# 48 of 392 indirect gathers done in the first stage, through a DRAM buffer in edge order

### What is the reference?

```python
h0 = maximum(layernorm(x, axis=-1), 0)
h = (h0 - mean(h0, 0)) * rsqrt(var(h0, 0) + EPS) * gamma + beta      # statistics over all nodes
a_in = segment_sum((h @ W_in + b_in)[src] * iw[:, None], dst, N)
a_out = segment_sum((h @ W_out + b_out)[dst] * ow[:, None], src, N)
xi = concatenate((a_in, a_out), 1) @ W_x2i + b_x2i                   # 512 wide
hh = h @ W_h2h                                                       # 512 wide
i_i, i_n = split(xi, 2, axis=1); h_i, h_n = split(hh, 2, axis=1)
gate, new = sigmoid(i_i + h_i), tanh(i_n + h_n)
out = x + new + gate * (h - new)
```

### Which lines change?

For tiles 4, 8, ..., 192, in the direction IN, the gather is no longer issued in the edge stage. The last 48 of the 96 clears alternate with these 48 gathers, which write into the eight gather slots; four at a time are stored to a new DRAM buffer, `early_rows`. GpSimd waits for all of these stores before its first gather of the edge stage. SyncE loads each of the 48 tiles (128 KB) from that buffer into its slot when the slot was read. VectorE's wait for a tile in slot 0 is split over the two sources. The loop of clears is unrolled.

```diff
+    EARLY = 4
+    early = [(t, IN) for t in range(SLOTS, TILES, SLOTS)]
+    early_rows = nc.dram_tensor("early_rows", [len(early) // EARLY, P, EARLY, D], F32).ap()
...
+        early_slots = pres_flat[:, GATHERED:NEW].rearrange("p (k f) -> p k f", k=2 * EARLY)
...
             sp.wait_ge(h_ready, GROUPS)
+            for k in range(2):
+                sp.wait_ge(early_stored[k], 16 * len(range(k, len(early) // EARLY, 2)))
+            for k, (t, d) in enumerate(early):
+                before(sp, g_ready, t, SLOTS)
+                sp.dma_start(xg[d][t % SLOTS], early_rows[k // EARLY, :, k % EARLY, :]).then_inc(early_in, 16)
             sp.wait_ge(spare_used, 1)
...
-            with pool.Fori(1, CLEARS // CLEARS_AHEAD) as i:
-                for k in range(CLEARS_AHEAD):
-                    pool.wait_ge(pre_cleared[k], i * 16)
-                    pool.dma_start(pre_by_p[:, bass.ds((i * CLEARS_AHEAD + k) * (CLEAR * H2), CLEAR * H2)],
-                                   zeros).then_inc(pre_cleared[k], 16)
+            def clear(n):
+                pool.wait_ge(pre_cleared[n % CLEARS_AHEAD], n // CLEARS_AHEAD * 16)
+                pool.dma_start(pre_by_p[:, n * CLEAR * H2:(n + 1) * CLEAR * H2], zeros).then_inc(pre_cleared[n % CLEARS_AHEAD], 16)
+
+            def gather_early(k):
+                t, d = early[k]
+                batch = k // EARLY
+                if k % EARLY == 0 and batch >= 2:
+                    pool.wait_ge(early_stored[batch % 2], batch // 2 * 16)
+                nc.gpsimd.indirect_dma_start(
+                    out=early_slots[:, k % (2 * EARLY), :], out_offset=None, in_=x,
+                    in_offset=bass.IndirectOffsetOnAxis(ap=gather_cols[:, t, d:d + 1], axis=0)).then_inc(early_gathered[batch % 2], 16)
+
+            def store_early(batch):
+                half = batch % 2
+                pool.wait_ge(early_gathered[half], (batch // 2 + 1) * EARLY * 16)
+                pool.dma_start(flat(early_rows[batch]), flat(early_slots[:, half * EARLY:(half + 1) * EARLY, :])).then_inc(early_stored[half], 16)
+
+            first = CLEARS - len(early)
+            for n in range(CLEARS_AHEAD, first):
+                clear(n)
+            pool.wait_ge(edge_tables, 1)
+            for k in range(len(early)):
+                clear(first + k)
+                gather_early(k)
+                if k >= EARLY and k % EARLY == EARLY - 1:
+                    store_early(k // EARLY - 1)
+            store_early(len(early) // EARLY - 1)
...
-            pool.wait_ge(edge_tables, 1)
+            for k in range(2):
+                pool.wait_ge(early_stored[k], 16 * len(range(k, len(early) // EARLY, 2)))
             for t in range(GATHERS_AHEAD):
                 for d in range(2):
-                    gather(t, d)
+                    if (t, d) not in early:
+                        gather(t, d)
             for t in range(TILES):
                 for d in range(2):
                     scatter(t, d)
-                    if t + GATHERS_AHEAD < TILES:
+                    if t + GATHERS_AHEAD < TILES and (t + GATHERS_AHEAD, d) not in early:
                         gather(t + GATHERS_AHEAD, d)
...
             def spread_of(t, turn, b):
-                dve.wait_ge(gathered[b], turn * 32 + 32)
+                if b == 0:
+                    dve.wait_ge(gathered[b], turn * 16 + 32)
+                    if not is_first(t):
+                        dve.wait_ge(early_in, turn * 16)
+                else:
+                    dve.wait_ge(gathered[b], turn * 32 + 32)
```

More of the change, by code:

```diff
@@ L84, in build @@
     pre_by_p = pre.rearrange("(p r) f -> p (r f)", p=P)
+    EARLY = 4
+    early = [(t, IN) for t in range(SLOTS, TILES, SLOTS)]
+    early_rows = nc.dram_tensor("early_rows", [len(early) // EARLY, P, EARLY, D], F32).ap()
+    assert len(early) % EARLY == 0
     x_full = x[0:FULL * GROUP, :].rearrange("(g p r) f -> p g (r f)", p=P, r=ROWS)
@@ L232, in build @@
             "scaled_ready weight_hi_ready weight_lo_ready halved_ready vec_saved spare_used")
+        early_gathered = [sem(f"early_gathered_{k}") for k in range(2)]
+        early_in = sem("early_in")
+        early_stored = [sem(f"early_stored_{k}") for k in range(2)]
         gathered = [sem(f"gathered_{b}") for b in range(SLOTS)]
```

### What does the profiler show before the change?

How to read it: one execution, slowest core, us unless ns; L and a number is a source line. 1 busy time by engine, 2 the same in 40 slices (tenths; PEclk the granted TensorE clock), 3 DMA queues, 4 the chain that set the end, 5 groups by cost and what they waited for, 6 DMA issues and landing times.

```text
span 2448.0 us, 43529 instructions
## 1 busy us (share of the span) xinstructions
PE 2183.4 (89%) x10237; PEld 1676.0 (68%) x10237; DVE 2167.8 (89%) x7509; ACT 1551.6 (63%) x3058; POOL 1804.4 (74%) x1496
## 2 busy tenths in 40 slices
PE   3555554899999999999999999997999999999998
PEld 2444443577777777777777777775888888888886
DVE  3888887899999999999999999994999999999998
ACT  1666664566666666666666666665666666666665
POOL 3111112488888888888888888886999999999999
PEclk8555555999999999999999999999999999999999
DMA  8999996477777777777777778777777777777776
GB/s 330 398 398 400 403 399 251 101 125 124 123 124 124 124 123 124 124 124 123 123 125 124 123 123 125 123 124 137 247 284 278 275 278 279 283 282 280 276 275 228
DMA packets 147618, 516.21 MB, mean 211 GB/s; under 512 B 20844, under 2 KB 21624, under 8 KB 122616
## 3 DMA queue, kind: packets, MB, share of 16 engines
q0 software_dynamic: 90336, 259.32, 50.8%
q1 hardware_dynamic: 57240, 256.43, 29.2%
HBM read 258.68 MB, written 256.98 MB: 211 GB/s over the span
## 4 chain that ended last, share of the span: by engine, by line
DMA 36%; POOL 30%; issue 14%; DVE 13%; ACT 4%; PE 2%; SPq 1%; POOLq 0%; DVEq 0%; ACTq 0%
DMA pre_gates<-pres,rows_u 27%; POOL hs L481 10%; POOL hs L476 10%; DMA xs<-in_x 8%; POOL pres L444 6%; POOL pre_gates L458 2%; ACT hs L512 2%; DVE ln_stats L724 2%; POOL g L487 2%; DVE e_stats L805 1%; DVE out_lo L792 1%; DVE in_lo L787 1%; DVE junk L831 1%; ACT gT_hi L596 1%; DVE gT_lo L783 1%
## 5 line engine op out<-in xcount | busy, mean ns | idle before, releaser
L458 POOL DMA_INDIRECT pre_gates<-pres,rows_u x392 | 620.4, 1583 | 141.1 <-issue 115.9
L444 POOL DMA_INDIRECT pres<-in_x,gather_cols x392 | 385.4, 983 | 161.0 <-DMA pre_gates<-pres,rows_u 97.8
L512 ACT ACTIVATE hs<-xs,ln_b,ln_r 128x256 f32<-128x256 f32 (+1 forms) x782 | 416.1, 592 | 73.5 <-DMA xs<-in_x 73.5
L994 PE MATMUL psum<-ident,hs 128*128 128x128 f32 (+1 forms) x782 | 191.4, 426 | 179.8 <-ACT hs L512 179.7
L1026 PE MATMUL psum<-M_hi,gT_hi 128*128 128x512 f32 x784 | 326.8, 417 | 0.0
L1026 PE MATMUL psum<-Wh_hi,gT_hi 128*128 128x512 f32 (+1 forms) x782 | 311.3, 398 | 0.0
L1028 PE MATMUL psum<-M_hi,gT_lo 128*128 128x512 f32 x784 | 310.6, 396 | 0.0
L1027 PE MATMUL psum<-M_lo,gT_hi 128*128 128x512 f32 x784 | 309.6, 395 | 0.0
L1027 PE MATMUL psum<-Wh_lo,gT_hi 128*128 128x512 f32 (+1 forms) x782 | 309.6, 396 | 0.0
L1028 PE MATMUL psum<-Wh_hi,gT_lo 128*128 128x512 f32 (+1 forms) x782 | 308.2, 394 | 0.0
L994 PEld LDWEIGHTS psum<-ident,hs 128*128 128x128 f32 (+1 forms) x782 | 153.1, 223 | 218.5 <-issue 153.5
(11 more groups left out here) (148 smaller groups left out, 5331.5 us busy)
## 6 DMA issues: line engine op xcount, KB each, us to landing
pre_gates<-pres POOLq DMA_DIRECT2D x98, 1024.0 KB, 7.5
xs<-in_x SPq DMA_DIRECT2D x194, 512.0 KB, 5.3
pres<-pre_gates SPq DMA_DIRECT2D x97, 1024.0 KB, 6.9
out<-g SPq DMA_DIRECT2D x97, 512.0 KB, 4.8
pres<-in_x,gather_cols POOLq DMA_INDIRECT x392, 3.7
pre_gates<-pres,rows_u POOLq DMA_INDIRECT x392, 4.9
Wx<-in_L_gnn_W_x2i POOLq DMA_DIRECT2D x2, 512.0 KB, 8.4
xs<-in_x SPq DMA_DIRECT2D x2, 336.0 KB, 6.6
```

The lines of the kernel that those rows point to most:

```text
L444: nc.gpsimd.indirect_dma_start(out=xg[d][t % SLOTS], out_offset=None, in_=x, in_offset=bass.IndirectOffsetOnAxis(ap=gather_cols[:, t, d:d ...
L458: nc.gpsimd.indirect_dma_start(out=pre, out_offset=bass.IndirectOffsetOnAxis(ap=rows_u[:, t % SLOTS, d:d + 1], axis=0), in_=pre_new[d][t % ...
L512: ins = nc.scalar.activation(hs[0:n_p, b, j, :], xs[0:n_p, b, j, :], ACT.Relu, bias=ln_b[0:n_p, bass.ds(group, 1), j], scale=ln_r[0:n_p, b ...
L994: ins = transpose(hT_ps1[b][c][:, j * n_p:(j + 1) * n_p], hs[0:n_p, b, j, c * P:(c + 1) * P], ident[0:n_p, 0:n_p])
```

### How long did it take before?

| what | before |
|---|---|
| median of 3 runs | 2457.25 us |
| the profiled execution, and its span | 2449.6 us, 2448.0 us |
| busy, share of the span: PE, DVE, ACT, POOL | 89%, 89%, 63%, 74% |
| gathers (line 444), mean | 392, 983 ns |
| scatters (line 458), mean | 392, 1583 ns |
| DMA rate in the stretches 100 to 200, 500 to 1000 and 1700 to 1800 us | 400, 124, 257 GB/s |

### What happened to the run time?

The kernel needs nearly the same time, 0.41% less.

The kernel after takes 2448.28 us, the median of 7 runs (2442.61 to 2451.11), against 2457.25 us for the kernel before in the same comparison; the ratio is 0.9959, with a 95% interval of 0.9945 to 0.9974. The forecast was 2443 us, with a range of 2430 to 2465. The profiled execution of after took 2445.47 us, with a span of 2443.4 us, 4.6 us under the span before.

What follows compares the result with a forecast made beforehand. The edge stage was taken as bound by GpSimd's descriptor work, with a second limit right behind. From 2457 us, 20 us gained there less 6 us charged for the first stage left 14: 2443 us, range 2430 to 2465.

Steps and rivals of the forecast that it cites:

- The second term: Ahead of the edge stage: a late first gather and some slower x loads, charged at 6 us.
- The edge stage: Edge stage: GpSimd's descriptor work sets 6.34 us a tile; one gather of eight fewer saves 20 us over 195 steps.
- another chain: Edge stage: VectorE, ScalarE and TensorE alternate, out_lo every 6.19 us; this second limit takes over and caps the gain.
- SyncE's loads: Edge stage: loads of the stored rows have about three tiles of slack and should not show.
- The first stage: First stage, DMA engines full: 2 x 6.3 MB more, some 31 us, need not delay x; 6 us charged.
- its first gather of the edge stage: GpSimd, start of edge stage: moves from 393.8 to about 425 us, still ahead of the first ReLU at 439.3.
- The load that lands at 403.6 us: First stage: taken as the last x load, with DMA share only 0.29 from 425 to 450 us.
- strongest way to the other side: First stage: extra traffic holds x back in proportion, all 31 us ahead of edge stage, 2468 us; slower overall 0.18.

Runs made afterwards that it cites:

- the edge part alone: Kernel before, clears in their loop, but SyncE loads 48 edge-stage tiles from consecutive rows of x instead of GpSimd gathers: 2429.78 us against 2452.49.
- the early part with the written-out clears: Kernel before with clears written out and 48 early gathers and 12 stores among them, rows unused, all 392 edge gathers kept: 2462.97 us against 2449.67.

### Why was the prediction right in sign and range, and which term was off?

**The main cause of what was measured** is two terms of opposite sign. With 48 gathers less on GpSimd the edge stage got 20.2 us shorter, and x came in later, so that the stage began 16.2 us later. These two are read from one traced execution of each kernel. By the medians of the runs the edge part alone, with the clears in their loop, is worth 22.7 us; the change measured 9.0, so the rest of it costs 13.7. The second term was forecast at 6 us, and its cause was not the one that was named. That the time lay in the range all the same is owed to the range, which was 35 us wide.

**The edge stage: right in cause and size.** The prediction said that GpSimd's descriptor work sets 6.34 us a tile, that another chain stands behind it at 6.19 us, and that the gain is capped there: 20 us. From the first to the last out_lo 1227.9 us became 1207.7; in the six kernels with fewer gathers the gain was 18.6 to 24.6 us. That there is a cap was shown by taking away 96 gathers instead of 48 (the rows then loaded from consecutive rows of x): 2432.99 and 2432.86 us, no difference. SyncE's loads did not show, as forecast: with the edge part alone, in its loop form, the edge stage was 1207.5 us and the kernel 22.7 us faster than before.

**The first stage: the term was mis-sized, and for a wrong reason.** The prediction charged 6 us for a late first gather and some slower loads of x, because most of the 31 us of added traffic could run in the idle DMA time after x. For GpSimd this was right: its first gather of the edge stage came at 430.8 us (forecast: about 425), and the first ReLU, for which it has to wait anyway, at 454.5. But it took for granted that x nearly keeps its pace until then, and x did not: from the first to the last statistics over x 376.5 us passed instead of 364.2, and the first out_lo came at 476.9 us instead of 460.7. (The load that lands at 403.6 us, which the prediction took for the last of x, is the last but one; the last lands some 3 us later. That changes nothing.)

**What slowed x was first of all the written-out loop of clears, which the prediction passed over.** To put the early gathers between the clears the change writes their loop out, and that alone, in the kernel before, with no early transfer, cost 11.7 us (2464.15 against 2452.49 us, ratio 1.0040, 1.0025 to 1.0055), with 372.3 us for x. Written out, GpSimd issues the next clear about 0.3 us after one has landed, in the loop about 0.6 us. A fill of 0.2 us and a wait for it, put ahead of each written-out clear, made that about 0.5 us and took the time back to 1.0011 of before (0.9999 to 1.0022) and x to 367.8 us. So the short pause after each clear is what x gained by: the DMA engines are full either way (a share of 1.01), and x gets what the clears leave. The bytes show it: from 100 to 380 us SyncE's queue, which carries x, moved 39.33 MB beside 72.61 of GpSimd's in the kernel before, 37.97 beside 73.33 written out, and 38.85 beside 72.40 with the pause.

**The early transfers come on top, but do not add up.** Early gathers and stores with the edge stage of before cost 13.3 us, 1.6 more than the written-out clears alone, which is within their intervals; x then took 378.8 us. And with the pause put into the whole change x still took 374.0 us, and the ratio (0.9951, 0.9934 to 0.9968) cannot be told from that of the change (0.9959). Each of the two, re-issue without a pause and early transfers, is enough to take most of what x can lose. The Trainium skill ("DMA: Bandwidth & Descriptors", section "Queues, rings and completion order") says that each DMA engine goes round the queues that have work for it, a packet at a time. By that rule a queue that always has work takes its full turn however many bytes are behind it, and the bytes of x agree: 37.97 MB with the clears written out alone, 37.60 with the change. The packets that the traces count fit turns only roughly: 9970 of GpSimd's queue and 10805 of SyncE's before, 10071 and 10424 written out, but 11938 and 10330 with the change. The turns themselves no run here shows.

**The prediction's strongest way to the other side** was that all 31 us would lie ahead of the edge stage, in proportion to the bytes. That is not what happened. When 12 clears, as many bytes as were added, were held back until x was through, x was not earlier but later (381.2 us).

**The sum.** The edge part with the loop, -22.7 us, and the early part with the written-out clears, +13.3 us, are -9.4 us; the change measured -9.0 us (2448.28 against 2457.25, 0.9959, 0.9945 to 0.9974). The forecast was -14: 20 for the edge stage was 2.7 too low, 6 for the first stage some 7 too low.

**What stays open.** With the 12 clears held back the DMA engines moved less in all, 388 GB/s from 100 to 380 us against 400 before and with the change, and each of the two queues moved less than before (71.77 and 36.73 MB). x had the same part of the bytes as with the change (34%), and was slowest because the total was lower; why the total fell is not explained. It fell as well with the pause put into the change (394 GB/s). How a pause of 0.3 us shifts bytes from one queue to the other inside the DMA engines is inferred and not seen. And which engine holds the edge stage at 6.19 us is read from the chain of waits, which has VectorE and ScalarE in it from 1003 to 1011 us and not the TensorE that the prediction named as well. No run tried it, and TensorE, busy for all 600 us from 1000 to 1600 us (594 before), is not ruled out.

### What carries over to other kernels?

Where one stream is on the path and another fills the rest of the DMA engines, the pace at which the filler is re-issued is part of the tuning: cost any rewriting of its loop like a change of its own, even if it moves the same bytes. When work is taken off the engine that sets the pace, look at the start of the stage, where that engine still has a lead, for the period of the next limit; it caps the gain. And bytes that are moved "where the DMA is idle later" are only free if the stream in front keeps its share until then.

### What did the runs show of the hardware that had not been expected?

Some 0.3 us more between a clear's landing and the next issue, 94 times, are worth 0.4% of this kernel: from the first to the last statistics over x 364 to 365 us passed with the loop (two kernels), 372 to 374.5 us written out (three kernels) and 367.8 us written out with a pause, at 396 to 400 GB/s in all of them. One indirect gather of 128 rows of 1 KB takes GpSimd 0.98 us and a gap of 0.30, and 1.01 us in the kernels where SyncE loads some of the tiles (500 to 1600 us).
